# The up weights of sparse expert blocks move by DMA in two pieces, GpSimd copies the down ones

### Which function is being tuned?

```python
# 8 experts, 128 -> 512 -> 128, each token uses its two best
def _L0_ffn_ref(x, w_router, w1, b1, w2, b2):
    probs = softmax(xf @ w_router)
    topk_w, topk_idx = top_k(probs, 2)
    weights = sum(topk_w[..., None] * one_hot(topk_idx, 8), axis=1)
    h = gelu(einsum('te,ieh->tih', xf, w1) + b1)
    out = einsum('tih,ihe->tie', h, w2) + b2
    return sum(out * weights[..., None], axis=1)

x = x + 0.5 * L0_ffn(layernorm(x))
x = x + L0_attn(layernorm(x))
x = x + 0.5 * L0_ffn(layernorm(x))
x = x + 0.5 * L1_ffn(layernorm(x))
x = x + L1_attn(layernorm(x))
x = x + 0.5 * L1_ffn(layernorm(x))
```

### What was edited?

The up weights no longer go through GpSimd: SyncE issues a DMA from SBUF to SBUF for each of two pieces of 128 x 512 for a half. So that one piece is contiguous, `w_all` is laid out with the high and low parts of the first two units' columns side by side, then those of the other two. Piece k of half h waits until TensorE has done unit k of half h - 2, and unit k waits for piece k alone; the pieces count on the four semaphores `w_staged`. GpSimd copies only the down weights. SyncE's order of loads, stores and pieces is written anew.

```diff
-            w_parts = w_all.rearrange("p (e k l h) -> p e k l h", e=NE0, k=2, l=2)
+            w_parts = w_all.rearrange("p (e k c l h) -> p e k c l h", e=NE0, k=2, c=2, l=2)
...
-            def hi_lo(out_bank, w_hi, w_lo, x_hi, x_lo, start, stop):
+            def hi_lo(out_bank, w, m, x_hi, x_lo, start, stop):
+                at = m // 2 * HID + m % 2 * P
+                w_hi, w_lo = w[:, at:at + P], w[:, at + 2 * P:at + 3 * P]
...
+            def up_loaded(h, k):
+
+                return 64 * (occ + 1) + 16 * (NBLK * occ + h // 2 + 1)
...
-                if not dense(i) and c % 2 == 0:
-                    nc.tensor.wait_ge(s["w_taken"], taken("up", sub(i, c)))
+                if not dense(i):
+                    h, k = sub(i, c), c % 2
+                    nc.tensor.wait_ge(w_staged[2 * (h % 2) + k], up_loaded(h, k))
...
-                        nc.tensor.wait_ge(s["w_taken"], taken("down", sub(i, c)))
+                        nc.tensor.wait_ge(s["w_taken"], NSUB * occ + sub(i, c) + 1)
...
-            def take_up(g, j, ex_):
-                if j > 1:
-                    g.wait_ge(s["up_ready"], U0 + HC * D + 2 * (j - 1))
-                nc.gpsimd.tensor_copy(w_up[j % 2], w_all[:, bass.ds(ex_ * (4 * HID), 2 * HID)]).then_inc(s["w_taken"], 1)
+            def take_up(q_, h, k, at):
+
+                if h > 1:
+                    q_.wait_ge(s["up_ready"], U0 + HC * D + 2 * (h - 2) + k + 1)
+                q_.dma_start(w_up[h % 2][:, k * HID:(k + 1) * HID].bitcast(F32),
+                             w_all[:, bass.ds(at * (4 * HID) + k * HID, HID)].bitcast(F32)).then_inc(w_staged[2 * (h % 2) + k], 16)
...
-                of = {0: nc.gpsimd.value_load(expert_t[0:1, 0:1], min_val=0, max_val=NE0 - 1)}
-                take_up(g, 0, of[0])
-                for j in range(NSUB + 2):
-                    if j + 1 < NSUB:
-                        of[j + 1] = nc.gpsimd.value_load(expert_t[0:1, j + 1:j + 2], min_val=0, max_val=NE0 - 1)
-                        take_up(g, j + 1, of[j + 1])
-                    if j > 1:
-                        take_down(g, j - 2, of.pop(j - 2))
+                for j in range(NSUB):
+                    take_down(g, j, nc.gpsimd.value_load(expert_t[0:1, j:j + 1], min_val=0, max_val=NE0 - 1))
...
-                x_load(0)
-                q_.wait_ge(s["x_ld0"], 16 * (per_ld[0] * occ + 1))
-                for i in range(1, 7):
-                    x_load(i)
-                for i in range(NBLK):
-                    if i + 7 < NBLK:
-                        x_load(i + 7)
+                def expert(h):
+                    return nc.sync.value_load(expert_t[0:1, h:h + 1], min_val=0, max_val=NE0 - 1)
+
+                def store(i):
...
+                x_load(0)
+                for h in range(2):
+                    at = expert(h)
+                    for k in range(2):
+                        take_up(q_, h, k, at)
+                x_load(1)
+                x_load(2)
+                for t in range(NBLK + 4):
+                    if t + 1 < NBLK:
+                        at = expert(2 * t + 2)
+                        take_up(q_, 2 * t + 2, 0, at)
+                    if t + 3 < NBLK:
+                        x_load(t + 3)
+                    if t > 3:
+                        store(t - 4)
+                    if t + 1 < NBLK:
+                        take_up(q_, 2 * t + 2, 1, at)
+                        at = expert(2 * t + 3)
+                        take_up(q_, 2 * t + 3, 0, at)
+                        take_up(q_, 2 * t + 3, 1, at)
```

More of the change, by code:

```diff
@@ L746, in load0, with in_pairs @@
                                   a["L0_ffn_w2"][e].rearrange("(c p) o -> p c o", p=P)).then_inc(w_staged[e % 4], 16)
+            def in_pairs(m):
+                return m.rearrange("p k (c h) -> p k c h", c=2)
             def w_hi_act(e):
                 nc.scalar.wait_ge(w_staged[e % 4], 32 * (occ * NE0 // 4 + e // 4 + 1))
-                nc.scalar.copy(w_parts[:, e, :, 0, :], w_stage[e % 4]).then_inc(s["w_hi"], 1)
+                nc.scalar.copy(w_parts[:, e, :, :, 0, :], in_pairs(w_stage[e % 4])).then_inc(s["w_hi"], 1)
             def w_lo_dve(v, e):
                 v.wait_ge(s["w_hi"], NE0 * occ + e + 1)
-                nc.vector.tensor_tensor(w_parts[:, e, :, 1, :], w_stage[e % 4], w_parts[:, e, :, 0, :], ALU.subtract).then_inc(s["w_lo"], 1)
+                nc.vector.tensor_tensor(w_parts[:, e, :, :, 1, :], in_pairs(w_stage[e % 4]), w_parts[:, e, :, :, 0, :], ALU.subtract).then_inc(s["w_lo"], 1)
             def keep0(e):
@@ L761, in reload0 @@
                 if e > 3:
-                    nc.sync.wait_ge(w_staged[e % 4], 32 * 3)
+                    nc.sync.wait_ge(w_staged[e % 4], 32 * 3 + 16 * NBLK)
                 for k in range(2):
@@ L927, in up0 @@
                     if dense(i) and occ:
-                        nc.tensor.wait_ge(w_staged[i % 4], 32 * (3 + i // 4))
+                        nc.tensor.wait_ge(w_staged[i % 4], 32 * (3 + i // 4) + 16 * NBLK)
                     elif dense(i):
                         nc.tensor.wait_ge(s["w_lo"], i + 1)
-                if not dense(i) and c % 2 == 0:
-                    nc.tensor.wait_ge(s["w_taken"], taken("up", sub(i, c)))
+                if not dense(i):
+                    h, k = sub(i, c), c % 2
+                    nc.tensor.wait_ge(w_staged[2 * (h % 2) + k], up_loaded(h, k))
                 if u > 3:
@@ L939, in up0 @@
                         m = 2 * (c % 2) + k
-                        last = hi_lo(bank[u % 4][:, k * HB:(k + 1) * HB], w[:, m * P:(m + 1) * P], w[:, HID + m * P:HID + (m + 1) * P],
+                        last = hi_lo(bank[u % 4][:, k * HB:(k + 1) * HB], w, m,
                                      xh[q][:, at], xl[q][:, at], True, True)
@@ L944, in up0 @@
                 w = w_all[:, i * 4 * HID:i * 4 * HID + 2 * HID]
-                hi_lo(bank[u % 4][:], w[:, c * P:(c + 1) * P], w[:, HID + c * P:HID + (c + 1) * P], xh[q][:], xl[q][:], True, True).then_inc(s["up_ready"], 1)
+                hi_lo(bank[u % 4][:], w, c, xh[q][:], xl[q][:], True, True).then_inc(s["up_ready"], 1)
             def down0(i, c):
@@ L957, in down0 @@
                         m, of = 2 * (c % 2) + k, slice(k * HB, (k + 1) * HB)
-                        last = hi_lo(bank[4 + i % 2][:, at], w[:, m * P:(m + 1) * P], w[:, HID + m * P:HID + (m + 1) * P],
+                        last = hi_lo(bank[4 + i % 2][:, at], w, m,
                                      hh[u % RING][:, of], hl[u % RING][:, of], m == 0, m == HC - 1)
@@ L962, in down0 @@
                 w = w_all[:, i * 4 * HID + 2 * HID:(i + 1) * 4 * HID]
-                hi_lo(bank[4 + i % 2][:], w[:, c * P:(c + 1) * P], w[:, HID + c * P:HID + (c + 1) * P], hh[u % RING][:], hl[u % RING][:], c == 0,
+                hi_lo(bank[4 + i % 2][:], w, c, hh[u % RING][:], hl[u % RING][:], c == 0,
                       c == HC - 1).then_inc(s["down_done"], 1)
@@ L1360, in sync @@
                     for k in range(4):
-                        q_.wait_ge(w_staged[k], 32 * 4)
+                        q_.wait_ge(w_staged[k], 32 * 4 + 16 * NBLK)
                 else:
@@ L1977, in saves_done, with weights_taken @@
                     nc.sync.wait_ge(saved[c][b % 2], 48 * (b // 2 + 1))
+            def weights_taken(eng):
+                eng.wait_ge(moe0_sems["w_taken"], NSUB * (occ0 + 1))
+                for k in range(4):
+                    eng.wait_ge(w_staged[k], (64 + 16 * NBLK) * (occ0 + 1))
             def early_pe(i, c):
@@ L1995, in early_act @@
                     biased_act("k", 0, 6)
-                    nc.scalar.wait_ge(moe0_sems["w_taken"], 2 * NSUB * (occ0 + 1))
+                    weights_taken(nc.scalar)
                     part1_act("k", 0)
             def early_dve(v):
-                v.wait_ge(moe0_sems["w_taken"], 2 * NSUB * (occ0 + 1))
+                weights_taken(v)
                 split_dve(v, "k", 0)
@@ L2006, in early_pool @@
             def early_pool(g):
-                g.wait_ge(moe0_sems["w_taken"], 2 * NSUB * (occ0 + 1))
+                weights_taken(g)
                 split_pool(g, "q", 0)
```

### Where does the old version spend its time?

The page is one execution under the profiler, slowest core; times in us unless marked ns, Lnnn a source line. Parts: engine busy times, 40 slices in busy tenths (PEclk is TensorE's granted clock), DMA queues, the critical chain, the costliest instruction groups (busy, mean ns, idle before and its releaser), DMA issues.

```text
span 1496.3 us, 22065 instructions
## 1 busy us (share of the span) xinstructions
PE 1274.7 (85%) x7168; PEld 808.0 (54%) x7168; DVE 1162.4 (78%) x2382; ACT 882.2 (59%) x1534; POOL 588.5 (39%) x832
## 2 busy tenths in 40 slices
PE   5768887678899889998589887799999799899998
PEld 5558887522222223222268887766666344666665
DVE  7848879589989989898367988777877663777875
ACT  6746665347788768887568664533333476434432
POOL 6765667444544423511365647614330110201100
PEclk9978998769999989999889998899999898999999
DMA  7521353322212212210332122155452010055344
GB/s 263 145 84 42 127 179 112 120 88 84 86 45 88 83 43 69 90 34 2 138 151 64 44 70 62 59 122 112 103 125 62 16 30 21 1 115 114 80 92 114
DMA packets 95790, 130.09 MB, mean 87 GB/s; under 512 B 16565, under 2 KB 61077, under 8 KB 94653
## 3 DMA queue, kind: packets, MB, share of 16 engines
q1 hardware_dynamic: 88508, 114.00, 27.4%
q0 software_dynamic: 7168, 14.69, 3.3%
HBM read 80.66 MB, written 45.09 MB: 84 GB/s over the span
## 4 chain that ended last, share of the span: by engine, by line
PE 50%; DVE 29%; issue 8%; ACT 7%; DMA 4%; POOL 1%; SPq 1%; DVEq 0%; ACTq 0%; POOLq 0%
DVE shared L2212 6%; PE bank L1599 5%; DVE shared L993 4%; PE bank L2290 4%; PE pair L908 4%; PE pair L909 4%; PE pair L910 4%; PE pair L1511 3%; PE pair L2272 3%; PE pair L1513 3%; PE pair L1512 3%; DVE shared L991 3%; PE pair L2204 3%; DMA shared<-p_coef_rows 2%; ACT shared L2280 2%
## 5 line engine op out<-in xcount | busy, mean ns | idle before, releaser
L2212 DVE TENSOR_REDUCE shared<-pair 128x2 f32<-128x1024 f32 x256 | 309.9, 1218 | 39.5 <-PE pair L2204 36.8
L2280 ACT ACTIVATE shared<-pair 128x1024 f32<-128x1024 f32 x256 | 260.4, 1021 | 52.0 <-PE pair L2272 50.3
L993 DVE TENSOR_TENSOR shared<-shared 128x512 fp32r<-128x512 f32 x208 | 185.1, 900 | 85.8 <-ACT shared L983 82.6
L908 PE MATMUL pair<-shared 128*128 128x256 f32 (+1 forms) x704 | 234.0, 332 | 20.6 <-issue 9.3
L909 PE MATMUL pair<-shared 128*128 128x256 f32 (+1 forms) x704 | 223.4, 317 | 0.0
L910 PE MATMUL pair<-shared 128*128 128x256 f32 (+1 forms) x704 | 222.8, 316 | 0.0
L1566 ACT ACTIVATE shared<-pair 128x512 f32<-128x512 f32 x144 | 85.6, 595 | 183.2 <-PE pair L1513 183.1
L977 ACT ACTIVATE shared<-pair,shared 128x256 f32<-128x256 f32 x288 | 121.2, 474 | 96.4 <-PE pair L910 90.6
L1511 PE MATMUL pair<-shared 128*128 128x512 f32 x288 | 155.4, 540 | 5.1 <-DVE shared L1521 5.1
L908 PEld LDWEIGHTS pair<-shared 128*128 128x128 f32 x704 | 144.2, 205 | 28.7 <-issue 14.9
L910 PEld LDWEIGHTS pair<-shared 128*128 128x128 f32 x704 | 143.1, 203 | 6.4
(11 more groups left out here) (380 smaller groups left out, 2298.6 us busy)
## 6 DMA issues: line engine op xcount, KB each, us to landing
shared<-p_coef_rows SPq DMA_DIRECT2D x64, 512.0 KB, 6.5
shared<-xs_rows SPq DMA_DIRECT2D x36, 256.0 KB, 2.9
ys_rows<-shared SPq DMA_DIRECT2D x36, 256.0 KB, 2.1
w_keep<-shared SPq DMA_DIRECT2D x8, 1024.0 KB, 4.9
shared<-w_keep SPq DMA_DIRECT2D x16, 512.0 KB, 9.5
shared<-p_q_parts SPq DMA_DIRECT2D x64, 96.0 KB, 2.4
shared<-p_k_parts SPq DMA_DIRECT2D x64, 96.0 KB, 2.4
xs_rows<-shared SPq DMA_DIRECT2D x1, 4608.0 KB, 16.8
```

The costliest lines, as they stand in the source:

```text
L908: nc.tensor.matmul(out_bank, w_hi, x_hi, start=start, stop=False)
L993: nc.vector.tensor_tensor(hl[u % RING][:], hid[u % RING][:], hh[u % RING][:], ALU.subtract).then_inc(s["dve_done"], 1)
L2212: nc.vector.tensor_reduce(mneg[:, i, 2 * c:2 * c + 2], pair_of("max", b, m)[:], AX_X, ALU.max, negate=True).then_inc(s["mx_read"], 1)
L2280: nc.scalar.activation(probs[st % 2][:, 2 * p:2 * p + 2, :], pair_of("exp", b, 2 * st + p)[:], ACT.Exp, scale=scale).then_inc(s["exp_done" ...
```

### How fast was the old version?

| | |
|---|---|
| time, median of 3 executions (lowest to highest) | 1500.02 us (1492.97 to 1501.9) |
| the profiled execution: its own time, its span | 1498.0 us, 1496.3 us |
| busy, share of the span | PE 85%, DVE 78%, ACT 59%, POOL 39% |
| chain that ended last, by engine | PE 50%, DVE 29%, ACT 7%, DMA 4%, POOL 1% |
| the same chain, the lines of the sparse and dense blocks on DVE | L993 4%, L991 3% |
| busy in all, mean of one | L993 185.1 us, 900 ns (x208); L991, only in sparse blocks, x72; L1278 (GpSimd's up copy) 82.0 us, 1141 ns (x72) |
| DMA queue of SyncE and the others of its kind | 114.00 MB, 27.4% of 16 engines' span |

### What did the forecast say?

VectorE and TensorE were taken to limit the sparse blocks in turn; 25 us less for VectorE time given back on the path, against some 3 us charged for pieces behind saves, gave 1477 us, range 1452 to 1500 us.

### Did it help?

New time over old: 0.9721, so faster.

The changed kernel takes 1456.9 us in the median of 4 executions (1449.98 to 1461.14), beside 1498.51 us for the kernel before (1492.97 to 1501.9, 4 executions): ratio 0.9721, 95% interval 0.9672 to 0.977, so 34 to 49 us less. The prediction was 1477 us (1452 to 1500).

A forecast was written before the change was run, and what follows sets the result against it.

The forecast's parts named there:

- The stretching of VectorE's casts and subtractions: Sparse blocks: 28 casts 0.53 us and 56 subtractions 0.33 us too long, 33 us per 14 blocks, about 85 us for 36.
- That GpSimd's copies run beside the long ones: Sparse blocks: beside VectorE's long casts and subtractions runs GpSimd's copy of 1.1 us, often two back to back.
- Halving the copies: Sparse blocks: the change takes away half of GpSimd's copies, which gives VectorE 43 us of its time back.
- a little over half: Share of VectorE's 43 us in the sparse blocks that counts as time saved: 25 us, as other engines become limits.
- The pieces' cost: First occurrence: eight saves of 1 MB, 4.9 us each, stand ahead of pieces in the queue; some 3 us charged.
- The way to the other side: SyncE's queue and 1 MB more per block make pieces 1 us or more late per block: 1515 us; slower by over 1%: 0.10.
- the 7 us that a piece has: Sparse blocks: three units, 7 us, between a piece's buffer release and its use, enough as such a load lands in 2.9 us.

### Why was the prediction right, and why the gain was larger?

The time went the forecast way and lies in the range, near its lower edge: 1456.9 us, forecast 1477 us with 1452 to 1500. The saving was 41.6 us where 23 were forecast. The mechanism was right; one term of the sum was too small.

The cause of the gain is that GpSimd's copies inside SBUF make VectorE stand, and the change takes away half of them. With 4, 66 and 130 copies for which no engine waited, VectorE was busy for 1078.2, 1112.7 and 1142.6 us, and the two stretches with sparse blocks took 390.1, 406.8 and 431.5 us; the kernel before, with 144 copies, has 1162.4 and 445.4 us, the changed one, with 72, 1114.6 and 411.1 us. The new layout and the new order of SyncE without the DMAs changed nothing (ratio 1.0, 0.9979 to 1.0021).

Point by point:

- The stretching of VectorE's casts and subtractions was put at 85 us for both occurrences. With all but 4 copies gone VectorE is busy 84 us less than before (1162.4 to 1078.2). Right. That GpSimd's copies run beside the long ones was said from group means, which don't show it; the timelines do.
- Halving the copies was to give VectorE 43 us back. It got 46.2 us in the sparse stretches. Right.
- Of that, a little over half was to lie on the path (the chain of waits that sets the time), 25 us. This is the term that was mis-sized: the stretches became 34.3 us shorter, 74% of the 46.2, and that is with what the new DMAs cost. With these left out too, so with the halved copies alone, they were 40.1 us shorter (445.4 to 405.3) for 43.6 us of VectorE. The share was read as an average over all of these instructions, 105 of 253 us (they are busy for 248.5 us). The chain of the sparse stretches alone would not have given it either: it has the two lines for 101 of their 227 us there, 45%. But what was taken away is not an average part. From 66 to 130 copies the two lines' time on that chain rises from 38 to 85 us, more than VectorE's busy time does (29.9 us), and with half of the copies taken from the kernel before it falls from 101 to 46 us. So VectorE was the limit for much of the time with both sets of copies, and other engines took over once it had been relieved. From 4 to 66 copies the stretches grew by 16.7 us for 34.5 us of VectorE (48%), from 66 to 130 by 24.7 for 29.9 (83%); this comes from one traced execution of each, and the runs' times point the same way without settling it.
- From 130 copies that were 0.2 us apart to the 144 of the kernel before there are 13.9 us of time and 19.8 us of VectorE more, more than 14 copies explain at 0.5 us of VectorE each. In the kernel before, copies follow each other with no gap, mostly two and up to four at a time, and a subtraction took up to 4.8 us; in a kernel with as many copies, 0.17 us or more apart, VectorE was busy 20.7 us less. That gapless runs of copies cost VectorE extra is thus likely; the copies also lie at other places there, and a run of the kernel before with nothing but gaps put in wasn't made. What they cost in time is not shown: that kernel's stretches took 445.1 us, but TensorE waited 16.6 us for copies in it.
- The pieces' cost was put at 3 us, for the saves that stand ahead of them in the queue. TensorE waits 10.9 us for pieces, all between 160 and 235 us where the saves run, and 0.3 us in the second occurrence; with all pieces left out the sparse stretches are 5.8 us shorter and the ratio is the same (0.971). Small, as forecast. The sum of the prediction, 25 less 3, was thus 40.1 less 5.8 us in the stretches.
- The way to the other side, SyncE's queue and late pieces, did not come with four pieces per block. It is real a step further: with the second occurrence's down weights as four more pieces per block the ratio went to 1.0078, with SyncE issuing one piece in 1.2 us.
- One DMA per half in place of two pieces gives 12.6 us of the sparse stretches back (ratio 0.9804), so the two pieces are a part of what makes the change good. The prediction had only the 7 us that a piece has beside the 2.9 us that a load of its size takes, and no number for this.
- About 7 us of the difference between the two profiled spans (41.3 us) lie in parts that the change doesn't touch. Such parts differed by 4.9 us (attention) and 11.5 us (the part behind the experts) among this study's traces, so the gain that is shown to belong to the change is 34 us, the lower end of the interval of 34 to 49 us.

The granted TensorE clock rose from 0.90 to 0.94 and from 0.90 to 0.92 in the two stretches, with fewer pauses of TensorE; its busy time fell by 7.3 us for the same work. How much of the gain the clock bears was not separated, but it does not decide it: with the pieces left out the first stretch took 164.6 us at a granted clock of 0.91, beside 168.1 us at 0.94 in the changed kernel.

The Trainium skill, SBUF — State Buffer, section "SBUF: two separate sides", says that VectorE and GpSimd share one pair of ports by an exclusive lock held for a whole instruction, and that VectorE instructions with two inputs in SBUF (beside a GpSimd instruction that reads SBUF), or in a 2-port mode, need it. The traces agree: the subtraction (692 ns alone, up to 4777) and the cast (429 ns alone, up to 2623) were held, and VectorE's copy of the same size out of PSUM was not, though 9 of its 36 cases in the kernel before run beside a GpSimd copy. Nor was the subtraction of this size with one input in PSUM (at most 691 ns, 15 cases beside a copy). The profile doesn't name the cast's mode.

```profile
L1028 DVE COPY shared<-bank x36: 676/683/692, 148.4 to 968.7; 128x512 f32<-128x512 f32 x36
```

The same section says that DMAs and engines don't contend for SBUF; leaving 140 DMAs of 256 KB out left VectorE's busy time where it was (1118.6 us without, 1114.6 with them), which agrees.

### What carries over to other kernels?

Where the profile shows one VectorE instruction with a median near its minimum and a maximum of several times that, look at what GpSimd does at those moments: a copy for which nobody waits can still be dear. Here a hardware queue took half of the copies over at a cost of about 6 us of 411, as long as its issues (0.65 us each, 1.2 us with a read of an address) and its bytes fitted into the block's time. Price such a load at the margin, with the engine as loaded as it is, and not by its average share of the chain: the average was 42 to 45% here, and 74% came back, with the cost of the DMAs in it.

### What did the runs show of the hardware?

- VectorE doesn't just lose the rest of one GpSimd copy. It waited through four gapless copies, 4.0 us, while 0.17 us between two copies was enough for it to get in.
- A DMA inside SBUF of 256 KB with an address from a register costs SyncE about 0.65 us, and about 1.2 us if the address is read from SBUF before each. Ten DMAs of 256 KB in a block ran the 16 DMA engines at 0.92 and 325 GB/s.
